# Exponentials five steps behind the maxima in place of six, and the packed maxima in two transfers

## The chip, the cores and the metric

The kernel runs on one core of one Trainium2 chip, in one launch. The metric is the device time of that launch in microseconds. On the core TensorE multiplies matrices into PSUM, VectorE, ScalarE and GpSimd work on PSUM or SBUF, and SyncE (SP) issues the transfers. Each engine runs its own list of instructions in order and waits on semaphores for the others.

## What is computed

Two blocks on x of 4 x 512 tokens and 128 channels, in float32. The first block adds a gated linear recurrence and a local-attention network of two layers. The second block, where the change lies, is

```
xn = layernorm(x)
# attention: 16 heads of 8 channels, causal softmax over 512 keys
q, k, v = heads(xn @ Wq.T), heads(xn @ Wk.T), heads(xn @ Wv.T)
o = softmax(causal(q @ k.T * 8 ** -0.5)) @ v
# gated network: inputs and weights rounded to a 4-bit grid, blocks of 16
h = silu(fp4(xn) @ fp4(Wg).T) * (fp4(xn) @ fp4(Wu).T)     # 352 channels
x = x + o @ Wo.T + fp4(h) @ fp4(Wd).T
```

## The kernel before

The last stage is one loop over steps k (0 to STEPS - 1 = 42), written out by hand on every engine. A batch has 8 pairs of heads, so there are PAIRS1 = 32 pairs for four batches. In step k TensorE makes the scores of pair k, queries on the partitions (L1388, the causal mask added by L1392), in three portions p = 0, 1, 2, and VectorE takes each row's negated maximum (L1019) into nm. The softmax subtracts the maximum within a matmul: q_pack holds extra rows with the maxima, as three bfloat16 parts each, so the second scores, keys on the partitions (L1412), come out ready for the exponential. That second half of pair e = k - LAG runs LAG steps behind, with LAG = 6: scores in pB, six exponentials by ScalarE (L668), or three wide ones (L663) for e >= TAIL, where the maxima are done and pA and pC are free. GpSimd masks them (L452), TensorE multiplies with the values over two pairs at a time (L1432, weighted_values), a copy leaves PSUM (L626, drain_values), TensorE turns it (L1451), and VectorE divides by the sums (L1045, L1049). After each batch there is an output projection (L1461, L634, L1544) and a sum (L1057).

**How the maxima get into q_pack.** Half a batch (four pairs, 8 heads) at a time, g = 0 to 7. When the reductions of four steps are done, GpSimd splits them into three parts (L432 to L438, maxima_in_parts). At the end of the step k = 4g + 4 TensorE transposes them into nmT_bank, which is half of pE (L1489, rounded_maxima). At the start of the step after, ScalarE copies nmT_bank to nmT (L642, drain_maxima). SP then issues six DMAs of 4 KB, one for each part and parity of heads (L327), and TensorE waits for all of them before the first scores of pair e = 4g, in step 4g + 6.

**What else shares the loop.** In the steps k < LAG, which have maxima alone, TensorE does the gate and up products of the 16 token tiles (L1474, L1475, table GATED), ScalarE the Silu (L681) and VectorE the product (L999). From step LAG on VectorE quantises the result in seven small operations over two steps (L764 to L785), GpSimd in three (L360, L362, L422, quantised_hidden), TensorE transposes it (L1409) and makes the down product (L1385), and VectorE adds it (L1025). QUANT_AT = LAG and TILE_AT = QUANT_AT + 3 keep these at a fixed distance from the pairs e.

On GpSimd the order within the step of pair e is: quantised_hidden if e is even, maxima_in_parts if e % 4 == 2, then the three masks. On ScalarE it is: copy of the maxima, Silus, copy of the values, exponentials. pE's second half serves the odd gate tiles, the turned values, the output and the transposed maxima in turn, and waits keep them apart.

## Time and profile before

| | us |
|---|---|
| median of 3 runs | 755.35 (755.27 to 755.96) |
| the profiled run | 755.27 |
| its span, first to last instruction | 753.6 |

Mean granted TensorE clock over the span: 0.942 of full speed. Busy shares: TensorE 86%, VectorE 74%, ScalarE 59%, GpSimd 44%. These are means over stages with very different limits, so they are read only as a first orientation. The timeline gives each instruction's start and duration in order; in brackets stands the idle time of the engine just before it and what ended that. The chain of waits follows the work that ended last back from the end. Where an instruction waits for several things, the view names the one that came last by its own records, which can be a near tie.

### The profile page before, as it was taken

How to read it: one execution, taken by the hardware profiler on the slowest of the kernel's cores; microseconds unless marked ns; L12 is line 12 of the kernel's file. 1: busy time of each engine (PE TensorE's matmuls, PEld its weight loads, DVE VectorE, ACT ScalarE, POOL GpSimd, SP SyncE). 2: the span in 40 equal slices, each digit the busy share in tenths (PEclk: the TensorE clock that was granted, in tenths of full speed). 3: DMA queues.
4: the chain of work that ended last, by engine and by line, in shares of the span. 5: the costliest groups of instructions: out<-in, count | busy, mean ns of one | idle time of the engine just before them, and what ended most of it. 6: DMA issues, size and time to landing. Idle time of an engine off the chain costs nothing.

```text
span 753.6 us, 12396 instructions
## 1 busy us (share of the span) xinstructions
PE 647.7 (86%) x4649; PEld 373.4 (50%) x4649; DVE 559.4 (74%) x880; ACT 444.7 (59%) x735; POOL 332.6 (44%) x288
## 2 busy tenths in 40 slices
PE   3649999997889968999998889884986999999975
PEld 2227666776544435667666545442432444444322
DVE  5898999997236468999997428786778998876711
ACT  3838899997211258989998322344235555556663
POOL 5354666663003066666664042342005766552331
PEclk9968999999979999999999979996896999999998
DMA  6400000000000000000000000134300000000010
GB/s 200 129 0 1 2 1 1 2 1 1 1 1 0 0 2 1 1 1 3 1 1 2 1 0 1 42 100 111 84 1 2 2 2 3 2 2 3 2 45 14
DMA packets 17190, 14.51 MB, mean 19 GB/s; under 512 B 6210, under 2 KB 15212, under 8 KB 17132
## 3 DMA queue, kind: packets, MB, share of 16 engines
q1 hardware_dynamic: 17132, 13.73, 6.4%
q8 instruction: 37, 0.61, 0.4%
q14 instruction: 21, 0.17, 0.1%
HBM read 6.19 MB, written 1.05 MB: 10 GB/s over the span
## 4 chain that ended last, share of the span: by engine, by line
PE 40%; issue 5%; DVE 5%; POOL 4%; ACT 3%; SPq 2%; DMA 1%; ACTq 0%; POOLq 0%; DVEq 0%
PE pE L1432 4%; PE pB L1412 3%; PE pC L1286 3%; PE pB L1242 2%; PE pE L1325 2%; PE pC L1207 2%; SPq L327 2%; PE pA L1218 1%; PE pE L1211 1%; PE pA L1388 1%; PE pB L1296 1%; PE pA L1310 1%; PE pE L1267 1%; PE pA L1311 1%; PE pA L1392 1%
## 5 line engine op out<-in xcount | busy, mean ns | idle before, releaser
L376 POOL TENSOR_TENSOR arena<-arena 128x512 f32<-128x512 f32 x64 | 85.4, 1355 | 116.5 <-ACT arena L591 65.6
L385 POOL TENSOR_TENSOR rn<-ss,mhalf 128x16 f32<-128x16 f32 x32 | 104.8, 3275 | 14.4 <-DVE ss L874 11.5
L668 ACT ACTIVATE arena<-pB 128x512 f32<-128x512 f32 x156 | 75.6, 524 | 36.6 <-PE pB L1412 36.2
L452 POOL TENSOR_SCALAR_AFFINE_SELECT arena<-arena 128x256 f32<-128x256 f32 (+1 forms) x96 | 46.2, 506 | 94.7 <-ACT arena L668 80.2
L1286 PEld LDWEIGHTS pC<-arena 128*128 128x128 f32 x512 | 60.4, 193 | 16.5 <-ACT arena L551 16.3
L1286 PE MATMUL pC<-arena 128*128 128x128 f32 x512 | 65.6, 281 | 2.1 <-ACT arena L551 2.0
L1242 PE MATMUL pB<-identf,arena 128*128 128x128 f32 x256 | 38.0, 296 | 23.6 <-DVE arena L910 22.8
L1019 DVE TENSOR_REDUCE nm<-pA 128x2 f32<-128x1024 f32 (+1 forms) x64 | 51.2, 817 | 8.4 <-PE pA L1392 8.1
L547 ACT ACTIVATE arena<-pB 64x512 f32<-64x512 f32 x64 | 37.9, 592 | 31.5 <-PE pB L1242 30.9
L1432 PE MATMUL pE<-arena 128*9 128x256 f32 (+2 forms) x640 | 48.9, 383 | 5.9 <-POOL arena L452 3.1
L528 ACT ACTIVATE arena<-pC,b1e_sb 128x512 f32<-128x512 f32 (+1 forms) x24 | 16.4, 683 | 63.0 <-PE pC L1207 63.0
L395 POOL TENSOR_TENSOR rst<-var,mhalf 128x4 f32<-128x4 f32 x8 | 8.1, 1011 | 102.5 <-DVE var L964 102.5
L1019 DVE TENSOR_REDUCE nm<-pC 128x2 f32<-128x768 f32 (+3 forms) x52 | 41.3, 815 | 13.9 <-PE pC L1392 13.8
L896 DVE TENSOR_REDUCE mx<-pC 128x8 f32<-128x1024 f32 x32 | 39.2, 1224 | 14.6 <-PE pC L1286 14.5
L1325 PEld LDWEIGHTS pE<-arena 128*64 128x64 f32 x1024 | 32.4, 137 | 28.3 <-ACT arena L583 28.3
L1242 PEld LDWEIGHTS pB<-identf,arena 128*128 128x128 f32 x256 | 29.9, 150 | 31.1 <-DVE arena L910 31.0
L1412 PE MATMUL pB<-arena 64*128 64x512 bf16 (+2 forms) x220 | 42.9, 316 | 0.8 <-ACT arena L668 0.5
L1325 PE MATMUL pE<-arena 128*64 128x65 f32 x1024 | 36.9, 225 | 7.2 <-ACT arena L583 7.2
L910 DVE TENSOR_TENSOR arena<-arena,rn 128x1024 f32<-128x1024 f32 x32 | 41.5, 1298 | 1.8 <-POOL rn L385 1.8
L591 ACT ACTIVATE arena<-pA 128x1024 f32<-128x1024 f32 x32 | 32.8, 1025 | 16.1 <-PE pA L1311 16.1
L883 DVE TENSOR_TENSOR arena<-arena 128x512 f32<-128x512 f32 x64 | 41.7, 691 | 0.0
L872 DVE TENSOR_REDUCE ss<-arena 128x16 f32<-128x1024 f32 x32 | 38.7, 1208 | 4.1 <-ACT arena L594 4.0
(238 smaller groups left out, 1507.4 us busy)
## 6 DMA issues: line engine op xcount, KB each, us to landing
arena<-arena SPq DMA_DIRECT2D x48, 128.0 KB, 2.4
arena<-wqkv SPq DMA_DIRECT2D x2, 768.0 KB, 5.0
x_tok<-x SPq DMA_DIRECT2D x4, 256.0 KB, 3.9
out<-lru_out SPq DMA_DIRECT2D x4, 256.0 KB, 2.3
arena<-nmT SPq DMA_DIRECT2D x48, 4.0 KB
arena<-w SPq DMA_DIRECT2D x2, 341.0 KB
rope_sb<-rope SPq DMA_DIRECT2D x1, 512.0 KB, 3.9
arena<-wo SPq DMA_DIRECT2D x2, 256.0 KB
```

Source lines behind the costliest of these rows:

```text
L376: pool.tensor_tensor(ropeA[:, v].rearrange("p (h d) -> p h d", h=HEADS), raw[:, g % 2, v].rearrange("p (h d) -> p h d", h=HEADS), table[:, ...
L385: pool.tensor_tensor(rn[:, g % 2, :], ss[:, g % 2, :], mhalf[:, :], ALU.pow).then_inc(s("rn_done"), 1)
L452: pool.affine_select(v, v, [[0, v.shape[1]], [1, P]], ALU.is_ge, zero, base=0, channel_multiplier=-1).then_inc(s("e_masked"), 1)
L668: act.activation(slot[:, a, lo:hi], pB[:, a, 0:hi - lo], ACT.Exp).then_inc(s("e_done"), 1)
L883: dve.tensor_tensor(ropeB[:, v].rearrange("p (h a d) -> p h a d", h=HEADS, a=2), swapped, table[:, l, n, 1, pos, :].rearrange("p (a d) -> ...
L910: dve.tensor_tensor(qk_heads, qk_heads, rn[:, g % 2, :].unsqueeze(2).broadcast_to([P, 2 * HEADS, DH]), ALU.mult).then_inc(s("roped"), 1)
L1019: dve.tensor_reduce(nm[:, b % 2, qt, 2 * r:2 * r + 2], max_pair(k, p)[:, :, lo:hi], AX.X, ALU.max, negate=True).then_inc(s("m_done"), 1)
L1242: mm = pe.transpose(pB[:, k // 4, (k % 4) * P:(k % 4 + 1) * P], qk[:, c % 2, k * P:(k + 1) * P], identf[:, :])
L1286: mm = pe.matmul(dst, q_diag[:, c % 2, w, r, :, :].rearrange("p a q -> p (a q)"), keys, start=False, stop=(r == PAIRS - 1))
L1325: mm = pe.matmul(pE[64 * a:64 * a + 64, w, r * (DH + 1):(r + 1) * (DH + 1)], pT[:, u * P + 64 * a:u * P + 64 * a + 64], vals[:, e % 4, 2 * ...
L1412: mm = pe.matmul(bank[:, lo:lo + w], k_pack[h, r, b * SEQ + kt * P:b * SEQ + (kt + 1) * P], q_pack[h, r, b * SEQ + kt * P:(b + 1) * SEQ], ...
L1432: mm = pe.matmul(pE[32 * j:32 * j + DH1 + 1, 0, lo:hi], v_aug[:, b * TPB + kt, 4 * hg + j, :], pT1[:, (2 * h + j // 2) % PT_SLOTS, j % 2, ...
```

## The change

- LAG is 5, so each pair's exponentials run five steps behind its maxima, TAIL becomes 27 and STEPS 42. There are five steps with maxima alone; their gate and up tiles are dealt 4, 4, 3, 3 and 2 (with an empty place between the last two).
- The parts are stored in another order (parity, part, head), so that nmT's rows 0 to 11 and 12 to 23 each go out in one DMA of 12 KB to three rows of q_pack. There are two DMAs per half batch. The change was announced as two in place of twelve; the code before has six.
- rounded_maxima moves from the end of step 4g + 4 to its middle (after the second portion), drain_maxima into the same step, after the second exponentials (in step 4, after the first Silu). The scores that need the maxima come in step 4g + 5.
- On GpSimd, maxima_in_parts comes one pair later and ahead of quantised_hidden.
- For e >= TAIL the copy of the values is made by VectorE in place of ScalarE.

```diff
--- before.py
+++ after.py
@@ -38,7 +38,7 @@
 K_PACK = WORK + 8 * TOK // 2
 PART_AT = K_PACK + 8 * TOK // 2 + TILES * 16 * 9
 TWO_BF16_ONES = float(np.array(0x3F803F80, np.uint32).view(np.float32))
-LAG = 6
+LAG = 5
 PAIRS1 = BATCH * 16 // 2
 PT_SLOTS = 5
 PT_WIDTH = 10 * P
@@ -48,7 +48,7 @@
 STEPS = PAIRS1 + LAG + 5
 BLOCKS = PAIRS1 // 2
 VALUE_PARTS = (((0, 0, 256),), ((0, 256, 512),), ((1, 128, 512),), ((2, 256, 512),), ((3, 384, 512),))
-GATED = [[t for t in range(TILES) if t * LAG // TILES == k] for k in range(LAG)] + [[]] * 64
+GATED = ((0, 1, 2, 3), (4, 5, 6, 7), (8, 9, 10), (11, 12, 13), (14, None, 15)) + ((),) * 64
 QUANT_AT = LAG
 HALVES = 2 * BATCH
 HH = H1 // 2
@@ -216,8 +216,8 @@
         qsc = sb("qsc", [P, 2, 88])
         qrc = sb("qrc", [P, 88])
         nm = sb("nm", [P, 2, TPB, H1])
-        nm_res = sb("nm_res", [P, TPB, HH])
-        nm_parts = sb("nm_parts", [P, TPB, 3, HH], bf16)
+        nm_res = sb("nm_res", [P, TPB, 2, HH // 2])
+        nm_parts = sb("nm_parts", [P, TPB, 2, 3, HH // 2], bf16)
         nmT = sb("nmT", [3 * HH, 2, SEQ], bf16)
         r1 = sb("r1", [P, TPB * H1 // 4])
 
@@ -322,10 +322,9 @@
                 b, half = divmod(g, 2)
                 sp.wait_ge(s("nmT_done"), g + 1)
                 for a in range(2):
-                    for k in range(3):
-                        row = 64 * a + 8 * k + PARTS
-                        sp.dma_start(q_pack[row:row + 1, 4 * half:4 * half + 4, b * SEQ:(b + 1) * SEQ],
-                                     nmT[k * HH + a:(k + 1) * HH:2, g % 2, :]).then_inc(s(f"nm_packed{g}"), 16)
+                    row = 64 * a + PARTS
+                    sp.dma_start(q_pack[row:row + 17:8, 4 * half:4 * half + 4, b * SEQ:(b + 1) * SEQ],
+                                 nmT[12 * a:12 * a + 12, g % 2, :]).then_inc(s(f"nm_packed{g}"), 16)
             for b in range(BATCH):
                 sp.wait_ge(s("out_done"), b + 1)
                 sp.dma_start(out[:, b * TPB:(b + 1) * TPB, :], res[:, b % 2, :, :]).then_inc(s(f"stored{b}"), 16)
@@ -428,24 +427,25 @@
                 pool.wait_ge(s("m_done"), 16 * (g + 1))
                 if g >= 1:
                     pool.wait_ge(s("nmT_ps"), g)
-                src = nm[:, b % 2, :, HH * half:HH * (half + 1)]
-                pool.tensor_copy(nm_parts[:, :, 0, :], src).then_inc(s("nm_h"), 1)
+                src = nm[:, b % 2, :, HH * half:HH * (half + 1)].rearrange("p t (j a) -> p t a j", a=2)
+                pool.tensor_copy(nm_parts[:, :, :, 0, :], src).then_inc(s("nm_h"), 1)
                 pool.wait_ge(s("nm_h"), g + 1)
-                pool.tensor_tensor(nm_res[:, :, :], src, nm_parts[:, :, 0, :], ALU.subtract).then_inc(s("nm_r"), 1)
+                pool.tensor_tensor(nm_res[:, :, :, :], src, nm_parts[:, :, :, 0, :], ALU.subtract).then_inc(s("nm_r"), 1)
                 pool.wait_ge(s("nm_r"), g + 1)
-                pool.tensor_copy(nm_parts[:, :, 1, :], nm_res[:, :, :]).then_inc(s("nm_m"), 1)
+                pool.tensor_copy(nm_parts[:, :, :, 1, :], nm_res[:, :, :, :]).then_inc(s("nm_m"), 1)
                 pool.wait_ge(s("nm_m"), g + 1)
-                pool.tensor_tensor(nm_parts[:, :, 2, :], nm_res[:, :, :], nm_parts[:, :, 1, :], ALU.subtract).then_inc(s("nm_l"), 1)
+                pool.tensor_tensor(nm_parts[:, :, :, 2, :], nm_res[:, :, :, :], nm_parts[:, :, :, 1, :], ALU.subtract).then_inc(s("nm_l"), 1)
 
             zero = pool.to_reg(0.0)
             maxima_in_parts(0)
             for e in range(PAIRS1):
 
-                u = (e + LAG - QUANT_AT) // 2 - 1
+                k = e + LAG
+                if k % 4 == 0 and 1 < k // 4 <= HALVES:
+                    maxima_in_parts(k // 4 - 1)
+                u = (k - QUANT_AT) // 2 - 1
                 if e % 2 == 0 and 0 <= u < UNITS:
                     quantised_hidden(u)
-                if e % 4 == 2 and e // 4 + 1 < HALVES:
-                    maxima_in_parts(e // 4 + 1)
                 slot = pT1[:, e % PT_SLOTS, :, :].rearrange("p a (k c) -> p (a k) c", c=P)
                 for need, v in ((4, slot[:, 0:20:5, :]), (4, slot[:, 4:20:10, :]), (6, slot[:, 8:20:10, :])):
                     pool.wait_ge(s("e_done"), 6 * e + need)
@@ -617,7 +617,7 @@
                         projections(b - 2)
 
             def drain_values(e):
-                if e >= 5 and e % 2 == 1:
+                if 5 <= e < TAIL and e % 2 == 1:
 
                     h = (e - 5) // 2
                     act.wait_ge(s("pv_ps"), h + 1)
@@ -634,11 +634,11 @@
                     act.activation(on1T, pE[:, 1, :], ACT.Copy).then_inc(s("onT_done"), 1)
 
             def drain_maxima(k):
-                if k % 4 == 1 and 1 <= k // 4 <= HALVES:
+                if k % 4 == 0 and 1 <= k // 4 <= HALVES:
                     g = k // 4 - 1
                     act.wait_ge(s("nmT_ps"), g + 1)
                     if g >= 2:
-                        act.wait_ge(s(f"nm_packed{g - 2}"), 96)
+                        act.wait_ge(s(f"nm_packed{g - 2}"), 32)
                     act.activation(nmT[:, g % 2, :], nmT_bank, ACT.Copy).then_inc(s("nmT_done"), 1)
 
             def hidden_copied(t, a):
@@ -672,8 +672,11 @@
             for k in range(STEPS):
                 e = k - LAG
                 probs = 0 <= e < PAIRS1
-                drain_maxima(k)
-                for t in GATED[k]:
+                for n, t in enumerate(GATED[k]):
+                    if n == 1:
+                        drain_maxima(k)
+                    if t is None:
+                        continue
 
                     act.wait_ge(s("gu_ps"), t + 1)
                     if t >= 2:
@@ -683,6 +686,7 @@
                 for p in exponentials_causal(e) if probs else ():
                     if p == 1:
                         drain_tokens(k)
+                        drain_maxima(k)
                 if not probs:
                     drain_tokens(k)
 
@@ -1027,7 +1031,10 @@
                         if i != 1:
                             quantise(k, p)
                         for t in GATED[k][i - 1:i] if i >= 1 else ():
-                            hidden_values(t)
+                            if t is not None:
+                                hidden_values(t)
+                    for t in GATED[k][3:]:
+                        hidden_values(t)
                 if k == LAG:
 
                     dve.wait_ge(s("up_mul"), TILES)
@@ -1037,6 +1044,10 @@
 
                     h = (e - 5) // 2
                     b, hg = divmod(h, GROUPS)
+                    if e >= TAIL:
+                        dve.wait_ge(s("pv_ps"), h + 1)
+                        dve.wait_ge(s("oaugT_ps"), h)
+                        dve.tensor_copy(oaug, pE[:, 0, :]).then_inc(s("oaug_done"), 1)
                     dve.wait_ge(s("oaugT_ps"), h + 1)
                     src = pE[:, 1, :].rearrange("p (t h c) -> p t h c", t=TPB, h=4)
                     rr = r1[:, :].rearrange("p (t h) -> p t h", t=TPB)
@@ -1446,7 +1457,7 @@
                         pe.wait_ge(s("on_done"), h)
                     if hg == 0 and b >= 1:
                         pe.wait_ge(s("out_done"), b)
-                    pe.wait_ge(s("nmT_done"), min((k - 1) // 4, HALVES))
+                    pe.wait_ge(s("nmT_done"), min(k // 4, HALVES))
                     for i in range(TPB):
                         mm = pe.transpose(pE[:, 1, i * P:(i + 1) * P], oaug[:, i * P:(i + 1) * P], identf[:, :])
                     mm.then_inc(s("oaugT_ps"), 1)
@@ -1465,9 +1476,11 @@
             def gate_and_up(k, i):
 
                 for t in GATED[k][i:i + 1]:
+                    if t is None:
+                        return
                     if t >= 2:
                         pe.wait_ge(s("up_mul"), t - 1)
-                    if k > 4:
+                    if k >= 4 and t % 2:
                         pe.wait_ge(s("nmT_done"), 1)
                     bank = (pC, pE)[t % 2]
                     lhs = xqT[:, t // TPB, (t % TPB) * P:(t % TPB + 1) * P]
@@ -1482,11 +1495,11 @@
                     g = k // 4 - 1
                     pe.wait_ge(s("nm_l"), g + 1)
                     if g == 0:
-                        pe.wait_ge(s("up_mul"), GATED[k][-1] + 1)
+                        pe.wait_ge(s("up_mul"), GATED[k][0])
                     if e >= 6:
                         pe.wait_ge(s("on_done"), (e - 4) // 2)
                     for i in range(TPB):
-                        mm = pe.transpose(nmT_bank[:, i * P:(i + 1) * P], nm_parts[:, i, :, :].rearrange("p a h -> p (a h)"), identb[:, :])
+                        mm = pe.transpose(nmT_bank[:, i * P:(i + 1) * P], nm_parts[:, i, :, :, :].rearrange("p a k j -> p (a k j)"), identb[:, :])
                     mm.then_inc(s("nmT_ps"), 1)
 
 
@@ -1501,7 +1514,7 @@
                 if maxima and k % 8 == 0:
                     pe.wait_ge(s(f"packed{k // 8}"), PACKED)
                 if probs and e % 4 == 0:
-                    pe.wait_ge(s(f"nm_packed{e // 4}"), 96)
+                    pe.wait_ge(s(f"nm_packed{e // 4}"), 32)
 
 
                 for u in range(5):
@@ -1533,9 +1546,10 @@
                             key_scores(e, p, a)
                     if u == 2:
                         normalised_values(k)
+                        rounded_maxima(k)
                     if u == 4:
                         gate_and_up(k, 2)
-                        rounded_maxima(k)
+                        gate_and_up(k, 3)
                         transposed_values(k)
                 if e >= 12 and e % 8 == 4:
                     b = (e - 12) // 8
```

## Rows read from the trace of the kernel before

Pairs e are counted as above: pair e stands in step e + 6. L1388 with 64x512 opens a step with maxima.

**Rows 1.** The page's first line.
```profile
span 753.6 us, 12396 instructions
```

**Rows 2.** Timeline, TensorE, first steps: start us, us, engine, line, names [idle before <-releaser].
```profile
535.68 0.39 PE L1388 MATMUL pB<-arena 64*128 64x512 bf16 x2
...
541.04 0.39 PE L1388 MATMUL pA<-arena 64*128 64x512 bf16 x2
...
557.41 0.38 PE L1489 MATMUL pE<-identb,nm_parts 128*24 128x128 bf16 x4 [1.27 <-DVE arena L999]
...
558.57 0.83 PE L1474 MATMUL pC<-rope_sb,xs 128*128 128x352 f32 x2 [0.23 <-ACT nmT L642]
...
563.41 0.39 PE L1388 MATMUL pA<-arena 64*128 64x512 bf16 x2 [1.15 <-DMA arena<-nmT]
```

**Rows 3.** Timeline, TensorE, pairs 2 to 4.
```profile
580.12 0.60 PE L1489 MATMUL pE<-identb,nm_parts 128*24 128x128 bf16 x4 [3.10 <-POOL nm_parts L438]
...
586.19 0.39 PE L1388 MATMUL pA<-arena 64*128 64x512 bf16 x2
```

**Rows 4.** Timeline, TensorE, pairs 6 to 8.
```profile
604.88 0.39 PE L1489 MATMUL pE<-identb,nm_parts 128*24 128x128 bf16 x4 [0.65 <-POOL nm_parts L438]
...
611.18 0.39 PE L1388 MATMUL pA<-arena 64*128 64x512 bf16 x2
```

**Rows 5.** Timeline, TensorE, starts of pairs 20, 24 and 25.
```profile
686.76 0.39 PE L1388 MATMUL pA<-arena 64*128 64x512 bf16 x2 [0.31 <-DMA arena<-nmT]
...
707.34 0.39 PE L1388 MATMUL pA<-arena 64*128 64x512 bf16 x2 [1.15 <-DMA arena<-nmT]
...
711.62 0.49 PE L1388 MATMUL pC<-arena 64*128 64x512 bf16 x2
```

**Rows 6.** Timeline, TensorE, pairs 26, 28 and 31.
```profile
716.15 0.83 PE L1432 MATMUL pE<-arena 128*9 128x384 f32 x8
...
725.17 0.83 PE L1432 MATMUL pE<-arena 128*9 128x384 f32 x8 [1.91 <-DMA arena<-nmT]
...
736.96 0.62 PE L1432 MATMUL pE<-arena 128*9 128x256 f32 x8 [1.57 <-POOL arena L452]
```

**Rows 7.** DMA view, 558 to 564 us, then 520 to 753 us.
```profile
DMA packets 48, 0.02 MB, mean 4 GB/s; under 512 B 24, under 2 KB 48, under 8 KB 48
...
arena<-nmT SPq DMA_DIRECT2D x6, 4.0 KB
...
arena<-arena SPq DMA_DIRECT2D x17, 128.0 KB, 2.4
```

**Rows 8.** Chain of waits, 556 to 564 us: start us, us, what.
```profile
557.83 0.60 ACT nmT L642
...
561.05 0.57 SPq L327
...
561.67 1.69 DMA arena<-nmT
```

**Rows 9.** Timeline, VectorE, last reduction of pair 2's step.
```profile
578.95 0.68 DVE L1019 TENSOR_REDUCE nm<-pA 128x2 f32<-128x512 f32 x1
```

**Rows 10.** Timeline, ScalarE, second exponentials of pairs 7, 19 and 23.
```profile
607.58 1.08 ACT L668 ACTIVATE arena<-pB 128x512 f32<-128x512 f32 x2 [0.25 <-PE pB L1412]
...
683.52 1.09 ACT L668 ACTIVATE arena<-pB 128x512 f32<-128x512 f32 x2 [0.16 <-PE pB L1412]
...
704.19 1.08 ACT L668 ACTIVATE arena<-pB 128x512 f32<-128x512 f32 x2 [0.25 <-PE pB L1412]
```

**Rows 11.** Timeline, GpSimd, last part of the last half batch.
```profile
717.57 0.24 POOL L438 TENSOR_TENSOR nm_parts<-nm_res,nm_parts 128x32 bf16<-128x32 f32 x1
```

**Rows 12.** Groups by line and form, VectorE: count, busy us, mean ns, idle before.
```profile
L811 DVE TENSOR_TENSOR x_tok<-pC,x_tok 128x512 f32<-128x512 f32 x4 | 2.7, 684 | 0.0
```

**Rows 13.** Two stretches: length; PE, PEld, DVE, ACT, POOL busy (instructions); PEclk; DMA; GB/s.
```profile
570.20:583.90 13.70, 9.34 (x54) 2.96 (x56) 11.63 (x18) 5.97 (x13) 8.32 (x13) 0.51 0.01 2
...
716.10:725.20 9.10, 5.61 (x70) 1.91 (x72) 1.10 (x4) 5.78 (x8) 4.19 (x12) 1.00 0.04 13
```

## The prediction

> **What bounds the kernel now.** The change lies in the last stage alone, the second layer's attention and gated network, which runs to the end of a span of 753.6 [rows 1] and has begun before 535.68 [rows 2]. I read first the page, then the timeline of TensorE through that stage, because there a step of the loop can be told by its first L1388 group, and then, at each idle piece of TensorE, what ended it. I call the step of the exponentials by its pair e (0 to 31); the maxima run LAG steps ahead. Inside the stage four things take turns.
> - Steps with maxima alone: TensorE is dense with gate and up matmuls. A step with three token tiles takes 541.04 - 535.68 = 5.36 us [rows 2], so with four equal portions a tile is 1.34 and the maxima of a step 1.34.
> - Pairs 0 to 2 are VectorE's; TensorE then waits 3.10 for GpSimd's parts of the maxima [rows 3].
> - Pairs 3 to 25 are TensorE's own work without gaps, but for small waits for the parts (0.65, three times the same: pairs 6, 10, 14) [rows 4] and for the packed maxima's transfers (0.31 and 1.15) [rows 5].
> - At the end ScalarE, with two more waits, 1.91 for the transfer and 1.57 [rows 6].
> So a removed instruction counts little; what counts is the hand-over of each half batch: last maxima, GpSimd's parts, four transposes (L1489), ScalarE's copy (L642), SP's DMAs (L327), first scores of the next four pairs. There are eight of these.
>
> **The hand-over's last leg.** The title speaks of twelve DMAs; the code has six per half batch [rows 7], and the new code has two. Now: the copy ends at 558.43, the DMAs are issued one after another every 0.62 us, and the last lands 1.69 after its issue [rows 8]; TensorE starts at 563.41 [rows 2]. That is 4.98 for the first half batch; the sum 5 x 0.615 + 1.69 + 0.07 = 4.84 fits the others, so the first pays some 0.1 more at its first issues. With two DMAs it is one issue, one landing and the same 0.07. A landing costs 1.69 for 4 KB, and 2.4 for 128 KB [rows 7]; these are the bounds for 12 KB, and a straight line by size gives 1.74. I take 1.85, a tenth above the line, because the rows say nothing of a transfer between twelve rows and three. So the leg becomes 0.62 + 1.85 + 0.07 = 2.54 (2.65 for the first). Each 0.1 of landing moves the end by 0.7, since seven hand-overs end on it. By the Trainium skill (DMA: Bandwidth & Descriptors, on why a DMA increments its semaphore by 16) a transfer is spread over as many engines as divide the slowest dimension of both sides: four for the old one, which agrees with the 48 packets of six DMAs, four of data and four small ones each [rows 7], and three for the new, each with four packets in turn. By that the landing would be about 1.84 and the sum the one below; by the straight line it would be 0.8 lower.
>
> **Maxima-only steps (-2.5).** One goes, the 16 tiles stay, 4, 4, 3, 3, 2 per step. Its maxima don't vanish: they join a mixed step. TensorE now reaches L1489 at 557.41 after a wait of 1.27 for the last VectorE product [rows 2]. New: the same work without that wait, plus tile 14, less the third part of the maxima (0.36), less 0.2 of a wait inside: 557.41 - 1.27 + 1.34 - 0.36 - 0.2 = 556.9 to 557.1. GpSimd's parts come about 1.2 after the maxima of step 3, hence in time. The copy's end is 1.02 later [rows 2, 8], the transfer 2.65 more: 560.8. Beside that, tile 15 may start 1.16 after L1489 (558.57 - 557.41), takes 1.34, and its product comes 1.27 later, which pair 0 waits for: 560.9. So pair 0 starts at 560.9 instead of 563.41. The reordered drain in ScalarE's queue stands between two Silus that are ready later; it costs nothing, and 0.6 if that cover is gone.
>
> **Pairs 0 to 3 (+0.25).** VectorE sets the pace as before, all 2.5 earlier. Times from here are on the old clock, each shift added at the end. GpSimd's quantising no longer stands ahead of the parts: these now come after pair 2's masks. TensorE goes on with pair 3 without the 3.10, up to the second maxima, which need VectorE's last reduction of pair 2, finished at 578.95 + 0.68 = 579.63 [rows 9]. Maxima, values and scores at the low clock are some 2.5 us, the transposes come there, ScalarE's exponentials end 1.2 later (583.3), then 0.60 copy and 2.54: 586.45. Pair 4 starts at 586.19 now [rows 3]. The wait removed comes back as a wait for the transfer.
>
> **Pairs 7, 11, 15 (-1.1).** The transposes move from the end of the even pair's step to the middle of the odd one; the 0.65 goes [rows 4]. TensorE alone would save 0.65. But the copy must follow pair 7's second exponentials, which end at 607.58 + 1.08 = 608.66 [rows 10], now 0.65 + 0.33 earlier: 607.68. With 0.60 and 2.54 it is 610.82, where pair 8 starts at 611.18 now: -0.36, three times. GpSimd's parts are ready some 0.2 before TensorE asks.
>
> **Pairs 19 and 23 (+1.4).** These steps are shorter, so the leg sticks out. Exponentials end at 684.61 and 705.27 [rows 10]; less 0.33 (transposes moved), plus 0.60 and 2.54: 687.42 against 686.76, and 708.08 against 707.34 [rows 5]. So +0.65 and +0.75.
>
> **Pairs 26 to 28 (+1.5).** Now pair 26 (without maxima) starts at 716.15 and pair 28 at 725.17, 9.02 later [rows 6]. New, pair 26 has maxima and takes as long as pair 24, 711.62 - 707.34 = 4.28 [rows 5, 6]. In pair 27 scores wait for pair 26's last exponentials, an estimated 0.7; its two wide exponentials (1.02 each) and the copy end 3.7 later than the step's start, the transfer at 6.25: 10.5 in all. The parts are ready 1.66 after the old step's start (717.57 + 0.24) [rows 11] and in the new step about 2.3 after its start, before the copy can run. A step fewer at the end is paid for by the mixed one.
>
> **Draining the values on VectorE (-1.05).** For pairs 27 to 35 the copy of the values leaves ScalarE's queue, where it stood behind three exponentials. The trace has no such copy on VectorE; its nearest row is an addition out of PSUM of the same 128x512, 0.68 [rows 12], against ScalarE's 0.60. It may cost 0.5 to 0.7; I take 0.7. Behind it on VectorE are only the reciprocal and product of the pair before, and TensorE for those. At pair 31 TensorE waits 1.57 [rows 6]; the row names GpSimd, but that mask is one that nobody needs yet, and ScalarE's copy ends at the same time. With the copy at once, 1.2 goes; two later copies give back 0.1 each, less a bit: -1.05.
>
> **Sum.** -2.5 + 0.25 - 1.1 + 1.4 + 1.5 - 1.05 = -1.5. The profiled run took 755.27 (span 753.6, 1.7 outside it; the median is 755.35, 0.1 more), so 753.7.
>
> **Rivals.**
> 1. The early wait really goes. If TensorE's clock is up again by pair 3 (it is at 1.2 GHz from 570.2 to 583.9 by its row, mean 0.51 [rows 13]), the 2.5 there becomes 1.7 and short waits vanish too: about -2 more, 751.7. For: 3.1 us of idleness inside that stretch go. Against: VectorE bounds these pairs.
> 2. The steady gain fails: parts come after TensorE asks, since my margin is 0.2 us, and VectorE is nearly full. -1.1 goes: 754.8.
> 3. Slower: the landing. At 2.4 [rows 7] seven hand-overs lose 0.55 each: 753.7 + 3.85 = 757.5. Above a landing of 2.06 the whole gain is gone, above about 2.3 it is slower than the bound below. Against: 12 KB is near 4.
> 4. The clock falls. TensorE kept 2.4 GHz through 716.1 to 725.2 with 5.61 busy of 9.1 [rows 13]; new pair 27 has some 3.1 busy of 6.25. A fall for 10 us makes a group like L1388 0.61 long in place of 0.39; some 7 us of TensorE's work stretch by 0.45: +3.1, 756.8.
> 5. The change does less than it says in one respect, the count of DMAs; that is in the sum.
>
> **Chances.** About 0.2% (1.5 us) is what can be told from no change: under 753.8 faster, over 756.9 slower. The forecast with 0.8 either way: 0.40, of it 0.24 faster. Rival 1: 0.17. Rival 2: 0.13, same. Rival 3: 0.12 and rival 4: 0.12, each a little over half slower. Something better than all: 0.06. Faster 0.47, same 0.39, slower 0.14. Range: down to rival 1 with a landing of 1.69 (-1.1), 750.8, up to nearly rival 3, 757.3.
>
> **What would show it.** Pair 0 about 2.5 us earlier, by the first masks' or exponentials' start. L327 twice per half batch, 2.4 to 2.7 from the copy's end to TensorE. No wait for L438 of more than 0.3 at any L1489. Waits of TensorE for the transfer at pairs 4, 8, 12, 16 (0.3) and above 1 us at 20, 24 and 28. No wait of 1.57 at pair 31. I am wrong where the landing is over 2.1, where the clock's falls are elsewhere, or where waits at 20, 24, 28 are missing.

## The result and the profile after

| | before | changed |
|---|---|---|
| median, us | 755.47 (4 runs, 755.27 to 755.96) | 759.49 (4 runs, 758.06 to 760.71) |
| ratio of the runs | | 1.0052 (95% interval 1.0032 to 1.0071) |
| profiled span | 753.6 | 758.1 |
| last stage, from its first L1388 (after: L1399) to the end | 225.0 | 229.0 |

The changed kernel is 0.5% slower. I forecast 753.7 us, 0.2% faster. Lines from the page of the changed kernel:

```profile
span 758.1 us, 12364 instructions
...
PE 653.1 (86%) x4649; PEld 375.4 (50%) x4649; DVE 561.1 (74%) x885; ACT 442.2 (58%) x733; POOL 335.0 (44%) x288
...
PEclk9868999999989989999999989996995999999998
```

TensorE has as many matmuls as before and is busy 5.4 us longer (647.7 before), at a mean granted clock of 0.938 in place of 0.942: a first sign that part of the work ran at a lower clock. The shares say nothing else. The stage began at 528.56 before and at 529.14 after; the change touches nothing ahead of it, so I set every time off from the stage's own start. The step of pair e stands now in step e + 5, and the line numbers are shifted (new number first): L1399 is L1388, L1423 is L1412, L1443 is L1432, L1502 is L1489, L326 is L327.

The rows of TensorE's timeline after that answer to [rows 2], [rows 3], [rows 4], [rows 5] and [rows 6]; they are the starts of pairs 0, 4, 20, 24 and 28, the parts' transposes of pair 7, and two waits in pairs 29 and 31:

```profile
561.29 0.39 PE L1399 MATMUL pC<-arena 64*128 64x512 bf16 x2 [1.29 <-DMA arena<-nmT]
...
584.48 0.39 PE L1399 MATMUL pC<-arena 64*128 64x512 bf16 x2 [1.40 <-DMA arena<-nmT]
...
606.80 0.39 PE L1502 MATMUL pE<-identb,nm_parts 128*24 128x128 bf16 x4 [0.37 <-POOL nm_parts L437]
...
687.29 0.39 PE L1399 MATMUL pC<-arena 64*128 64x512 bf16 x2 [1.02 <-DMA arena<-nmT]
...
708.61 0.39 PE L1399 MATMUL pC<-arena 64*128 64x512 bf16 x2 [1.91 <-DMA arena<-nmT]
...
728.12 1.33 PE L1443 MATMUL pE<-arena 128*9 128x384 f32 x8 [1.90 <-DMA arena<-nmT]
...
735.84 0.62 PE L1443 MATMUL pE<-arena 128*9 128x256 f32 x8 [1.15 <-DVE xs L1050]
...
741.34 0.62 PE L1443 MATMUL pE<-arena 128*9 128x256 f32 x8 [0.47 <-DVE xs L1050]
```

The 3.10 for the parts at pair 2 is gone and a wait of 1.40 for the transfer stands two steps later; pairs 20 and 24 wait longer than before (0.31 and 1.15 there), and pair 28 as long (1.91 there), although the stretch that ends with it became longer. The group at 728.12 takes 1.33 where the same one took 0.83 [rows 6]. The difference to the kernel before, from like rows of both timelines and counted from the stage's start, builds up so (the stretch from pair 28 to 29 ends with the output projection):

| stretch | forecast | measured | what |
|---|---|---|---|
| to pair 0 | -2.5 | -2.70 | a step with maxima alone less |
| pairs 0 to 4 | +0.25 | +0.41 | 3.10 gone, 1.40 in its place |
| pairs 4 to 5 | 0 | +1.43 | TensorE at 1.2 GHz |
| pairs 5 to 16 | -1.1 | 0.0 | GpSimd's parts late, experiment 6 |
| pairs 16 to 20 | +0.65 | +0.82 | wait 1.02 |
| pairs 20 to 24 | +0.75 | +0.74 | wait 1.91 |
| pairs 24 to 28 | +1.5 | +1.68 | hand-over in the last steps |
| pairs 28 to 29 | 0 | +1.30 | TensorE at 1.2 GHz |
| pair 29 to the end | -1.05 | +0.25 | wait of 1.15, then 1.09 back |
| sum | -1.5 | +3.9 | |

Where does a hand-over's time go now? The chain of waits of the changed kernel at pair 24:

```profile
704.88 0.59 ACT arena L668
705.47 0.47 ACT nmT L642
705.94 0.02 issue
705.96 0.70 SPq L326
706.65 0.04 issue
706.70 1.87 DMA arena<-nmT
708.56 0.05 issue
708.61 0.39 PE pC L1399 x2
```

One issue of 0.74 with its gap, one landing of 1.87, counted from the start of the second issue, and 0.05: 2.67 from the copy's end to TensorE, where six transfers took 4.84. I had taken 1.85 for the landing; the issue is 0.12 longer than that of a 4 KB transfer ([rows 8]: 0.57 with 0.05 between). TensorE's clock in the two stretches that cost 1.4 and 1.3 us (stretch, length, busy time of PE, PEld, DVE, ACT, POOL, PEclk, DMA, GB/s), changed kernel:

```profile
582.80:585.00 2.20, 0.80 (x6) 0.30 (x5) 0.00 (x0) 0.95 (x4) 1.18 (x2) 0.99 0.03 11
585.00:588.40 3.40, 3.40 (x26) 0.67 (x24) 2.39 (x3) 1.08 (x2) 3.24 (x3) 0.50 0.00 0
588.40:591.80 3.40, 3.40 (x37) 1.76 (x29) 2.52 (x7) 1.47 (x4) 1.67 (x3) 1.00 0.00 0
...
724.90:728.30 3.40, 1.17 (x14) 0.63 (x14) 0.55 (x2) 1.09 (x3) 1.40 (x3) 1.00 0.15 54
728.30:731.70 3.40, 3.40 (x23) 0.63 (x16) 0.00 (x0) 1.08 (x2) 0.00 (x0) 0.50 0.29 108
```

TensorE was busy 0.80 of 2.20 and 1.17 of 3.40 us, waiting for the transfer, and then did its densest work at half the clock. Before, the clock was 1.00 up to the same group [rows 13], and the group took 0.83 [rows 6].

### The profile page after: what moved, and what is told of

It is laid out like the page before. It is cut to its first block, busy times and chain, and to the rows that moved or that the text cites. A ratio compares the mean times of both kernels' runs of the same rounds, so it can differ in the third digit from the quotient of the medians.

```text
span 758.1 us, 12364 instructions
## 1 busy us (share of the span) xinstructions
PE 653.1 (86%) x4649; PEld 375.4 (50%) x4649; DVE 561.1 (74%) x885; ACT 442.2 (58%) x733; POOL 335.0 (44%) x288
## 3 DMA queue, kind: packets, MB, share of 16 engines
HBM read 6.19 MB, written 1.05 MB: 10 GB/s over the span
## 4 chain that ended last, share of the span: by engine, by line
PE 41%; DVE 6%; issue 5%; POOL 4%; ACT 3%; DMA 1%; SPq 0%; ACTq 0%; POOLq 0%; DVEq 0%
PE pE L1443 5%; PE pB L1423 3%; PE pC L1297 3%; PE pB L1253 2%; PE pE L1336 2%; PE pC L1218 1%; PE pA L1229 1%; PE pE L1222 1%; PE pB L1307 1%; PE pE L1278 1%; PE pA L1321 1%; PE pA L1322 1%; DMA arena<-nmT 1%; PE pC L1121 1%; PE pA L1399 1%
## 5 line engine op out<-in xcount | busy, mean ns | idle before, releaser
L668 ACT ACTIVATE arena<-pB 128x512 f32<-128x512 f32 x162 | 78.8, 526 | 45.2 <-PE pB L1423 44.7
L1443 PE MATMUL pE<-arena 128*9 128x256 f32 (+2 forms) x640 | 51.0, 397 | 4.4 <-DVE xs L1050 2.5
L1023 DVE TENSOR_REDUCE nm<-pC 128x2 f32<-128x1024 f32 (+3 forms) x54 | 43.4, 823 | 9.9 <-PE pC L1403 9.5
L1423 PE MATMUL pB<-arena 64*128 64x512 bf16 (+2 forms) x226 | 45.2, 321 | 1.4 <-ACT arena L668 0.9
```

The lines of the kernel that those rows point to most:

```text
L668: act.activation(slot[:, a, lo:hi], pB[:, a, 0:hi - lo], ACT.Exp).then_inc(s("e_done"), 1)
L1023: dve.tensor_reduce(nm[:, b % 2, qt, 2 * r:2 * r + 2], max_pair(k, p)[:, :, lo:hi], AX.X, ALU.max, negate=True).then_inc(s("m_done"), 1)
L1423: mm = pe.matmul(bank[:, lo:lo + w], k_pack[h, r, b * SEQ + kt * P:b * SEQ + (kt + 1) * P], q_pack[h, r, b * SEQ + kt * P:(b + 1) * SEQ], ...
L1443: mm = pe.matmul(pE[32 * j:32 * j + DH1 + 1, 0, lo:hi], v_aug[:, b * TPB + kt, 4 * hg + j, :], pT1[:, (2 * h + j // 2) % PT_SLOTS, j % 2, ...
```

## The experiments

Stage times are of one profiled run each, and two things in them come with the clock and not with the edit that is tried. Pair 0 starts 0.3 us sooner after the stage's start in experiments 3 and 6 than in the changed kernel. And the last output projection runs at either level; these rows are of the changed kernel and of experiment 4:

```profile
752.50 2.07 PE L1558 MATMUL pE<-wqk_sb,xs 128*128 128x128 f32 x8 [0.69 <-ACT xs L634]
```

```profile
749.42 1.16 PE L1566 MATMUL pE<-wqk_sb,xs 128*128 128x128 f32 x8 [0.69 <-ACT xs L634]
```

It takes 2.07 or 2.08 in the kernel before, the changed one and experiments 2 and 6, 1.16 in experiments 4, 7 and 8, and 1.67 to 1.97 in the others. So what an edit is worth is read from stretches between like rows. The diffs are shortened to the lines that matter.

**1. The transfers alone.** The kernel before, LAG 6, with the parts stored and carried as in the changed one.

```diff
-                    for k in range(3):
-                        sp.dma_start(q_pack[row:row + 1, ...], nmT[k * HH + a:(k + 1) * HH:2, g % 2, :])
+                    sp.dma_start(q_pack[row:row + 17:8, ...], nmT[12 * a:12 * a + 12, g % 2, :])
```

> The kernel before with LAG 6, and only the part that carries the maxima in two transfers of 12 KB (with the changed storage of the parts). The trace of the changed kernel shows that a transfer leg now takes about 2.65 us from the copy's end to TensorE, where it took 4.84. If what the change gained is the shorter leg and what it lost is the lead of six steps, then the waits of the kernel before for the transfers at pairs 20, 24 and 28 (0.31, 1.15 and 1.91 us) go and the wait at pair 0 (1.15) goes in part: 751.5 to 752.5 us, with no transfer wait above 0.2 at pairs 20 and 24. Rival, that ScalarE and the last maxima bound these places anyway: 754.5 or more. It also shows whether the cast L435/L436 of GpSimd, 0.86 us in the changed kernel and 0.21 before, is long because of its new layout (then long here too) or because of its new place beside VectorE's L780 product (then 0.21 here).

Measured: 751.61 us, ratio 0.9939 (0.9917 to 0.9961) to the kernel before; stage 221.6. No wait of TensorE for a transfer is left in the stage. So the transfers are a gain of 0.6% by themselves, and the lead of five, with what came with it, loses 7.4 us of stage against this kernel. Its waits for the parts are as before or longer (3.64 at pair 2, 0.65 at pairs 6, 10 and 14). GpSimd's cast, in the new layout at its old place in time, is short (timeline, GpSimd, this kernel):

```profile
604.87 0.21 POOL L431 CAST nm_parts<-nm 128x32 bf16<-128x32 f32 x1
605.16 0.25 POOL L433 TENSOR_TENSOR nm_res<-nm,nm_parts 128x32 f32<-128x32 f32 x1
605.48 0.21 POOL L435 CAST nm_parts<-nm_res 128x32 bf16<-128x32 f32 x1
```

**2. The copies of the values back on ScalarE.** The changed kernel with

```diff
-                if 5 <= e < TAIL and e % 2 == 1:     # ScalarE
+                if e >= 5 and e % 2 == 1:
-                    if e >= TAIL:                    # VectorE: waits and tensor_copy(oaug, ...)
```

> The changed kernel with the copies of the values in the tail back on ScalarE. Theory: on VectorE the copy for pair 29 stands behind the output sum (L1068), which costs TensorE 1.15 us, and the copy for pair 31 saves about 1.1; so both cancel, and this kernel is within 0.7 us of the changed one, with the wait of about 1.5 us at pair 31 back and the 1.15 at pair 29 gone. Rival, that the copies on VectorE are worth the 1.05 us that I predicted: about 1 us slower than the changed kernel.

Measured: 760.07 us, ratio to before 1.0047 (1.0028 to 1.0065), stage 228.9 against 229.0. On VectorE as the change has it, the copies are worth nothing. TensorE's timeline has the old wait at pair 31 again, and none at pair 29:

```profile
741.42 0.62 PE L1439 MATMUL pE<-arena 128*9 128x256 f32 x8 [1.57 <-POOL arena L452]
```

**3. One copy ahead of the output sum.** The changed kernel; in pair 28's iteration VectorE copies for pair 29 before it waits for the output projection.

```diff
+                    if TAIL <= e + 1 < PAIRS1:
+                        dve.wait_ge(s("pv_ps"), (e - 4) // 2 + 1)
+                        dve.wait_ge(s("oaugT_ps"), (e - 4) // 2)
+                        dve.tensor_copy(oaug, pE[:, 0, :]).then_inc(s("oaug_done"), 1)
                     dve.wait_ge(s("out_ps"), b + 1)
```

> The changed kernel with one copy moved: VectorE copies the values for pair 29 ahead of the output sum of pair 28's step in place of behind it. Theory, the queue order costs 1.15 us: 1.0 to 1.3 us faster than the changed kernel (about 758.3), no wait of TensorE for the copy at pair 29. Rival, that ScalarE's exponentials bound the tail there anyway: no difference.

Measured: 758.5 us, ratio to before 1.0029 (1.0012 to 1.0046, which overlaps with the changed kernel's), stage 227.2, 1.8 less than the changed kernel. Of these, 0.3 stand ahead of pair 0 and 0.3 behind the start of the last projection; 1.2 lie between pair 28's output projection and pair 30, where the edit is. VectorE's timeline of the changed kernel, then of this one:

```profile
734.40 0.69 DVE L1068 TENSOR_TENSOR lru_out<-pE,x_tok 128x512 f32<-128x512 f32 x1 [7.56 <-PE pE L1558]
735.01 0.68 DVE L1050 COPY xs<-pE 128x512 f32<-128x512 f32 x1
```

```profile
731.70 0.69 DVE L1068 COPY xs<-pE 128x512 f32<-128x512 f32 x1 [5.66 <-PE pE L1447]
733.61 0.69 DVE L1072 TENSOR_TENSOR lru_out<-pE,x_tok 128x512 f32<-128x512 f32 x1 [1.22 <-PE pE L1562]
```

In the changed kernel VectorE stood idle for 7.56 us in front of a sum whose input was not there; for the last 1.8 of them the values for the copy behind it were ready (TensorE finished them at 732.56). Moved, the copy is done 2.5 us sooner, counted from the start of pair 28, and the wait of 1.15 is gone. Against experiment 2, which differs by the copies alone, the stage is 1.7 us shorter, 1.2 of it by the copies.

**4. The clock held.** The changed kernel with transposes whose result nobody reads, ahead of two of the waits.

```diff
+                if e == 4:
+                    pe.wait_ge(s("nmT_done"), 2)
+                    for _ in range(8):
+                        pe.transpose(pE[:, 1, 384:512], identf[:, :], identf[:, :])
+                if e == 28:
+                    pe.wait_ge(s("e_done"), 6 * e - 4)
+                    for _ in range(11):
+                        pe.transpose(pB[:, 1, 384:512], identf[:, :], identf[:, :])
```

> The changed kernel with 8 idle transposes of TensorE before it waits for the transfer of pair 4 and 11 before that of pair 28, into banks that nobody reads then. They are done before the transfer lands, so nothing is computed later. Theory, that the two falls of the clock right after these waits (585.0 to 588.4 and 728.3 to 731.7 us, 1.2 GHz) cost 1.55 and 1.3 us: the granted clock stays at 1.0 there, and the time is 2 to 3 us below the changed kernel (about 756.6) and varies less from run to run. Rival, that the stretches at the low clock are covered by the waits for ScalarE and VectorE: same time as the changed kernel. If the clock falls in spite of them, nothing is learned on the price.

Measured: 758.07 us, ratio to before 1.0031 (1.0013 to 1.0049), stage 226.9, 2.1 less than the changed kernel. The stretches of this kernel around the two waits:

```profile
580.90:583.10 2.20, 1.82 (x15) 1.14 (x14) 0.00 (x0) 0.93 (x4) 1.20 (x2) 1.00 0.03 11
583.10:586.50 3.40, 3.40 (x37) 1.52 (x35) 3.29 (x5) 1.88 (x4) 3.24 (x3) 1.00 0.00 0
723.10:726.50 3.40, 2.36 (x25) 1.83 (x25) 0.55 (x2) 1.09 (x3) 1.40 (x3) 1.00 0.14 52
726.50:729.90 3.40, 3.00 (x36) 0.96 (x28) 0.00 (x0) 2.26 (x3) 0.26 (x1) 1.00 0.29 109
```

Its timeline at pair 28:

```profile
726.33 0.83 PE L1443 MATMUL pE<-arena 128*9 128x384 f32 x8 [0.70 <-DMA arena<-nmT]
```

Both falls are gone and the group of 1.33 is 0.83 again. From the start of pair 4 to that of pair 5 it takes 1.45 us less than the changed kernel, and from pair 28 to its output projection 1.30 less: the two falls cost 2.75. But a third fall came at pair 24, where nothing was edited. The changed kernel's stretches around that wait, then this kernel's:

```profile
705.20:708.60 3.40, 1.40 (x15) 0.57 (x14) 1.24 (x3) 1.39 (x4) 1.40 (x3) 1.00 0.02 7
708.60:712.00 3.40, 3.39 (x35) 1.09 (x36) 2.34 (x3) 1.33 (x3) 0.00 (x0) 1.00 0.02 5
```

```profile
701.90:705.30 3.40, 1.40 (x16) 0.57 (x15) 1.24 (x3) 1.36 (x4) 1.40 (x3) 1.00 0.05 12
705.30:708.70 3.40, 3.40 (x24) 0.74 (x27) 1.23 (x1) 0.83 (x2) 0.00 (x0) 0.59 0.00 0
```

The wait is 1.91 in one and 1.90 in the other, and TensorE was busy 1.40 of 3.40 in both; one kept 2.4 GHz and the other lost 1.5 us from pair 24 to 25. So a wait's length alone doesn't say whether the clock falls. The 2.1 of stage are 2.75 less this 1.5, and 0.9 for the last projection, which ran at 2.4 GHz here. More work for TensorE made this stage faster; in the time the intervals of both kernels overlap. The time didn't vary less, 756.01 to 759.52.

**5. Six transfers with LAG 5.** The changed kernel with three transfers of four rows for each parity in place of one of twelve.

```diff
-                    sp.dma_start(q_pack[row:row + 17:8, ...], nmT[12 * a:12 * a + 12, g % 2, :])
+                    for k in range(3):
+                        row = 64 * a + 8 * k + PARTS
+                        sp.dma_start(q_pack[row:row + 1, ...], nmT[12 * a + 4 * k:12 * a + 4 * k + 4, g % 2, :])
```

> The changed kernel with the maxima carried again by six transfers of 4 KB per half batch (each is one part and one parity of heads), LAG still 5. Theory, that with LAG 5 each of seven or eight hand-overs ends on the transfer: each leg is 4.84 in place of 2.67, so 2.2 us are added at pairs 0, 4, 8, 12, 16, 20, 24 and 28, less what is slack now (about 0.2 at pairs 8, 12 and 16): 13 to 17 us slower than the changed kernel, 772 to 776 us, with a wait for the transfer at every fourth pair. Rival, that the transfers are the limit at pairs 0, 4, 20, 24 and 28 alone: about 11 us slower.

Measured: 785.78 us, ratio to before 1.0399 (1.0344 to 1.0454), 26 above the changed kernel where I expected 13 to 17. All eight hand-overs wait, pairs 8, 12 and 16 among them, with 1.9 us each:

```profile
564.16 0.39 PE L1400 MATMUL pC<-arena 64*128 64x512 bf16 x2 [3.41 <-DMA arena<-nmT]
589.73 0.61 PE L1400 MATMUL pC<-arena 64*128 64x512 bf16 x2 [3.09 <-DMA arena<-nmT]
619.26 0.39 PE L1400 MATMUL pC<-arena 64*128 64x512 bf16 x2 [1.92 <-DMA arena<-nmT]
...
731.78 0.61 PE L1400 MATMUL pC<-arena 64*128 64x512 bf16 x2 [4.08 <-DMA arena<-nmT]
755.23 1.47 PE L1444 MATMUL pE<-arena 128*9 128x384 f32 x8 [4.08 <-DMA arena<-nmT]
```

The waits of all eight are longer than the changed kernel's by some 15 to 17 us in sum, as the theory of the leg has it. The rest comes with the clock, which falls after most of these waits (stretches of this kernel):

```profile
619.80:623.20 3.40, 3.40 (x26) 0.67 (x24) 2.41 (x3) 1.09 (x2) 2.87 (x2) 0.51 0.00 0
647.10:654.00 6.90, 6.36 (x37) 1.77 (x37) 4.01 (x7) 2.06 (x4) 3.93 (x3) 0.51 0.01 3
705.20:712.00 6.80, 6.17 (x36) 1.74 (x36) 2.51 (x3) 1.87 (x4) 0.00 (x0) 0.50 0.00 1
```

With the long leg the lead of five costs 26 us more, some 10 of them beyond the length of the waits.

**6. The product out of the cast's way.** The changed kernel with VectorE's L780 one place later.

```diff
-                    for j in ((0,), (1, 2, 3), ())[third] if not late else ((4,), (5,), (6,))[third]:
+                    for j in ((0,), (1, 2, 3), ())[third] if not late else ((), (4,), (5, 6))[third]:
```

> The changed kernel with VectorE's quantising operations of the late step one place later: the product L780 stands after the second reduction and not after the first, so it isn't beside GpSimd's cast L435 any more. Theory, GpSimd's cast waits while VectorE's product of two SBUF operands runs: the cast takes 0.21 in place of 0.77 to 0.93 for the second to fifth half batch, and TensorE's waits of 0.37, 0.44 and 0.29 for the parts (pairs 7, 11, 15) go. Pairs 8, 12 and 16 then start up to 0.4 us earlier each; the time changes by less than 1.5 us. Rival, that the cast is long by its own layout or place in the queue: it stays at 0.8 to 0.9.

Timelines of the changed kernel, GpSimd and VectorE, at pair 7, and GpSimd's of this one:

```profile
605.56 0.86 POOL L435 CAST nm_parts<-nm_res 128x32 bf16<-128x32 f32 x1
```

```profile
605.47 0.88 DVE L780 TENSOR_TENSOR arena<-arena,qrc 128x704 f32<-128x704 f32 x1
```

```profile
600.91 0.21 POOL L435 CAST nm_parts<-nm_res 128x32 bf16<-128x32 f32 x1
```

The cast ended with the product, at 606.42 and 606.35; apart from it, it takes 0.21, at every half batch. The Trainium skill names such a cause (GPSIMD Engine Reference, the table of specifications, SBUF interfaces): GpSimd shares them with VectorE, and contends with its instructions of two SBUF inputs, which L780 is; the two rows agree. TensorE's waits for the parts at pairs 7, 11 and 15 are gone. At pairs 8 and 12 waits for the transfer, 0.24 and 0.20, stand in their place, and the stretches from pair 6 to 8, 8 to 12 and 12 to 16 are 0.14, 0.24 and 0.17 shorter, not 0.37 each. The single time, 754.79 beside 752.8 of span, comes with a stage of 228.0, 1.0 less than in the changed kernel; its stage only began 4.4 us sooner, which is not this edit's doing.

**7. Two transfers, LAG 6, the parts ahead of the quantising.** Experiment 1 with these lines of GpSimd exchanged.

```diff
+                if e % 4 == 2 and e // 4 + 1 < HALVES:
+                    maxima_in_parts(e // 4 + 1)
                 if e % 2 == 0 and 0 <= u < UNITS:
                     quantised_hidden(u)
-                if e % 4 == 2 and e // 4 + 1 < HALVES:
-                    maxima_in_parts(e // 4 + 1)
```

> Two transfers and LAG 6 (the first experiment's kernel) with GpSimd's parts of the maxima ahead of its quantising in the same step. Theory, the wait of TensorE for the parts (3.64 at pair 2, 0.65 at pairs 6, 10 and 14) goes, and with six steps of lead nothing comes in its place, as it did in the changed kernel, where the transfer's wait at pair 4 took 1.40 and the steady gain was lost: about 2 us at pair 3, where VectorE is next late, and 0.65 three times: 4 us under the first experiment, 747 to 748.5. Rival, that quantising 1.2 us later makes the hidden values late: no gain.

Measured: 749.12 us, ratio to before 0.9912 (0.9885 to 0.9940), stage 219.2, 2.4 less than in experiment 1 and not 4. Of the 2.4, 1.6 lie ahead of the last projection; 0.8 is that projection's clock. The waits for the parts are gone, and TensorE's timeline has others there:

```profile
581.62 0.61 PE L1387 MATMUL pA<-arena 64*128 64x384 bf16 x4 [1.90 <-DVE nm L1018]
```

At pair 3 it is VectorE, as expected; in the steady part 0.4 of each 0.65 came back as a wait for VectorE's additions.

**8. And the copies on VectorE, in the right order.** Experiment 7 with VectorE's copies for e >= TAIL, the one for pair 29 ahead of the sum, as in experiment 3.

> The kernel of e7 with the copies of the values in the tail on VectorE, the one for pair 29 ahead of the output sum. Theory: the waits of 1.57 at pairs 27 and 31, which the trace names GpSimd for and which are ScalarE's copy behind three wide exponentials, go in good part, each 0.7 to 1.2 us: 1.5 to 2.4 us under e7, 745 to 747. Rival, that GpSimd's masks are what TensorE waits for there, as the trace names: no change.

Measured: 748.93 us, ratio 0.9907 (0.9877 to 0.9938), stage 218.2, 1.0 less than in experiment 7, where 1.5 to 2.4 was expected, and in time not to be told apart from it. Nearly all of it, 0.9, is won at pair 31. The wait of 1.57 at pair 31 is 0.47 now, so it was ScalarE's copy and not GpSimd's mask; the wait at pair 27 is gone too, and 1.29 for the transfer came at pair 28:

```profile
721.04 0.83 PE L1439 MATMUL pE<-arena 128*9 128x384 f32 x8 [1.29 <-DMA arena<-nmT]
...
731.74 0.62 PE L1439 MATMUL pE<-arena 128*9 128x256 f32 x8 [0.47 <-DVE xs L1042]
```

**9. LAG 5 with everything mended.** The changed kernel with the edits of experiments 3, 4 and 6, and idle transposes also at pairs 20 and 24 (5 and 11, behind VectorE's product that uses the same bank).

> The changed kernel with all its avoidable losses mended at once: the copy for pair 29 ahead of the output sum, the product L780 out of the way of GpSimd's cast, and idle transposes ahead of the transfer's waits at pairs 4, 20, 24 and 28, which hold the clock. Theory: the queue order is worth 1.2 us, the two falls of the clock 2.8, the cast some 0.6, so the stage (229.0 us in the changed kernel's profile) takes 224 to 225, and the time is about 754.5 to 755.5, as the kernel before; it stays 5 us above two transfers with LAG 6 and the same mends (e8, 748.9), because the transfers' waits at pairs 4, 20, 24 and 28 (1.40, 1.02, 1.91, 1.90) come of the lead alone. Rival, that the shorter lead costs nothing once these are mended: 748 to 750.

Measured: 755.93 us, ratio to before 1.0008 (0.9987 to 1.0029), stage 224.7. It is where the kernel before is, and 0.9% above experiment 8, which has the same order of copies and transfers but leads by six. Up to pair 16 it is 1.7 us ahead of experiment 8; from there to pair 28 it loses 7.6, and 0.7 more in the last projection, by the clock. Of the 7.6, 0.6 are the idle transposes themselves: they end after the transfer has landed at pairs 20 and 24, and the stretches to these pairs are 0.4 and 0.2 us longer than in the changed kernel. The product L780 stands elsewhere too. What is left, 7.0 us lost from pair 16 to 28 against 1.7 won before, comes with the lead and with the places in the queues of the maxima's transposes and copy, which move with it; these were not tried apart.

## Why the prediction was wrong

**The leg and the lead: right but for the issue.** The transfer's landing (1.85 forecast, 1.85 to 1.89 measured), the start of pair 0, the wait that returns before pair 4, and the losses at pairs 20, 24 and 28 came out within 0.2 us each. The issue alone was too short in the sum, 0.62 for 0.74. Two workings were loose without harm: by the next row of the timeline, 545.35, a tile takes some 1.24 and a step's maxima 1.64, not 1.34 each; and the low end of the range adds up to 750.6, not 750.8. That the rows held no transfer between 4 and 128 KB was no danger; the third rival was not what happened. The three transfer engines with four packets each that the Trainium skill leads one to expect (DMA: Bandwidth & Descriptors, why a DMA increments its semaphore by 16 and not by 1) fit the traffic: two transfers of the changed kernel moved 24 packets of 1 KB with 6 small ones, three for each.

```profile
DMA packets 30, 0.02 MB, mean 4 GB/s; under 512 B 6, under 2 KB 30, under 8 KB 30
```

**The clock: the largest miss, 2.7 us.** I had it as the fourth rival with 0.12, for pair 28 alone and with 10 us of length, and left it out of the sum. Beside the falls that both kernels have, it fell twice, for 3.4 us each time, and at pair 4 too, where I had only asked whether an old fall would end sooner. The step that failed is "the wait removed comes back as a wait for the transfer": the returned wait was priced at its length, and the dense pair behind it at its old time. Experiment 4 took both falls away by keeping TensorE busy, and the two places became 1.45 and 1.30 us shorter; experiment 5, with longer waits, had more falls and lost more than its waits. Why the clock held at pair 24 in the changed kernel and fell there in experiment 4 stays open.

**The copies on VectorE: 1.3 us.** "Behind it on VectorE are only the reciprocal and product of the pair before": I looked at what is queued behind the copy and not at what stands ahead of it. For pair 29 that is the output sum, which waits for the whole projection. The gain at pair 31 was right (1.09 of 1.2), the loss at pair 29 (1.22) was missed. Experiments 2 and 3 show both: misplaced worth nothing, placed ahead worth 1.2 us.

**Pairs 7, 11 and 15: 1.1 us, the second rival.** "GpSimd's parts are ready some 0.2 before TensorE asks" took the four operations at the durations of [rows 11] and their neighbours. At their new place the third runs beside VectorE's product and takes 0.86 in place of 0.21. Experiment 6 returned the cast to 0.21; but it gave only 0.55 of the 1.1 in all three, since then the transfer was late, by 0.2. My 0.36 for each counted an issue at 0.62 where it is 0.74.

**The rest.** Both kernels' stages start at slightly different times (0.58 us in these two traces), which belongs to neither. Whether a lead of five can be made to pay in some other order of ScalarE's queue, with the copy ahead of the second exponentials, wasn't tried.

## What to carry to other kernels

When a change both shortens a transfer and spends the slack it had, cost the two apart: here the shorter transfer alone was worth 0.6%, and with the parts moved ahead in GpSimd's queue 0.9%, while the shorter lead used all of it up. A wait on TensorE in front of dense work costs its length and, where the clock falls after it, here 1.3 to 1.5 us more. Idle matmuls that end before the wait does can hold the clock there, but look at the later waits too: here another one brought a fall. And before a difference between two profiles is put down to an edit, compare them stretch by stretch, as the clock alone moved the last projection by 0.9 us. An instruction that is moved to another engine has to be read against what is queued ahead of it there, not only against what follows.

## What the runs showed of the hardware

- A 12 KB transfer of twelve 1 KB rows lands 1.85 to 1.89 us after the start of its issue and occupies the issuing queue for 0.70 (0.74 from one to the next), against 1.69 to 1.72 and 0.57 (0.62) for 4 KB of four rows. The first issues of the stage take longer: 0.85 for 12 KB, 0.68 for 4 KB.
- GpSimd's cast of 128x32 elements took 0.77 to 0.93 us when it ran beside VectorE's product of SBUF operands (0.88 us, 128x704), and 0.21 beside reductions from PSUM.
- Two stretches with TensorE busy 0.80 of 2.20 us and 1.17 of 3.40 us were each followed by 3.4 us at 1.2 GHz; with 1.82 and 2.36 busy in the same places, it stayed at 2.4 GHz. Two stretches with 1.40 busy of 3.40 differed: one was followed by 2.4 GHz, the other by 1.2.
- VectorE's copy of 128x512 elements out of PSUM takes 0.68 to 0.69 us, ScalarE's 0.57 to 0.63.
